# Smallest pair of expert slots last, and inputs stored by partition: an attention and mixture-of-experts layer on eight cores

### What is the reference?

```python
# x: (4, 8192, 1024) f32; all weights f32
Q = elu(x @ Wq.T + bq) + 1;  K = elu(x @ Wk.T + bk) + 1;  V = x @ Wv.T + bv
KV = einsum('bnd,bne->bde', K, V)                    # over all 8192 tokens
Z = einsum('bnd,bd->bn', Q, K.sum(1) + 1e-6)
h = layernorm(x + (einsum('bnd,bde->bne', Q, KV) / Z[..., None]) @ Wo.T + bo)
p = softmax(h @ Wr);  e = argmax(p)                  # 8 experts, one for each token
y = layernorm(h + max(p) * (gelu(h @ W1[e] + b1[e]) @ W2[e] + b2[e]))
```

### Which lines change?

The pair (16, 17), the two smallest slots, goes from fifth to ninth place in `PAIRS`. The host stores `xT`, `xn` and the four attention weights so that what one transfer writes to a partition is contiguous in HBM: 16 KB for a partition of each such 2 MB transfer, where before it was 8 runs of 2 KB (`xT`, `wkT`) or 4 runs of 4 KB (`xn`, the other weights). The layout of `wk_bf` on the chip follows `wkT`. Everything else is as it was.

```diff
--- before.py
+++ after.py
@@ -49,7 +49,7 @@
 NPOS = sum(NT)
 
 
-PAIRS = [(0, 8), (7, 15), (1, 9), (6, 14), (16, 17), (2, 10), (5, 13), (3, 11), (4, 12)]
+PAIRS = [(0, 8), (7, 15), (1, 9), (6, 14), (2, 10), (5, 13), (3, 11), (4, 12), (16, 17)]
 assert sorted(p for pr in PAIRS for p in pr) == list(range(NSLOT))
 
 STEPS = [(0, 0), (0, 1), (1, 0), (0, 2), (1, 1), (0, 3), (1, 2), (1, 3)]
@@ -79,9 +79,9 @@
     def dram(name, shape, dtype=F32, kind="ExternalInput"):
         return nc.dram_tensor(name, shape, dtype, kind=kind).ap()
 
-    xT = dram("xT", [D, S])
-    xn = dram("xn", [S, D])
-    wqT, wkT, wv, woT = (dram(n, [D, D]) for n in ("wqT", "wkT", "wv", "woT"))
+
+    xT, xn = (dram(n, [NBA * 128, DC * TB]) for n in ("xT", "xn"))
+    wqT, wkT, wv, woT = (dram(n, [2 * 128, DC * D // 2]) for n in ("wqT", "wkT", "wv", "woT"))
     bqh = dram("bq", [128, DC])
     boh = dram("bo", [1, D])
     bkh = dram("bk", [1, D])
@@ -345,7 +345,7 @@
                     t.wait_ge(zadd, 2 * (i - 1) + nh + 1)
                 for dc in range(DC):
                     mm = t.matmul(pb[nh][:, :], xt[b % 2][:, dc * TB + tl * 128:dc * TB + tl * 128 + 128],
-                                  wk_bf[:, dc * D + nh * 512:dc * D + nh * 512 + 512],
+                                  wk_bf[:, (nh * DC + dc) * 512:(nh * DC + dc) * 512 + 512],
                                   start=(dc == 0), stop=(dc == DC - 1))
                 mm.then_inc(kmm, 1)
 
@@ -1084,23 +1084,18 @@
 
     def prog_gp(g):
         def cast_w(dst, src, sem, half):
-
-            g.dma_start(dst[:, half * 4 * D:(half + 1) * 4 * D].rearrange("p (c o) -> p c o", c=4),
-                        src[half * 512:(half + 1) * 512, :].rearrange("(c p) o -> p c o", p=128)).then_inc(sem, 16)
+            g.dma_start(dst[:, half * 4 * D:(half + 1) * 4 * D], src[half * 128:(half + 1) * 128, :]).then_inc(sem, 16)
 
         def load_xt(b):
             at_ = b if b < NBA else b - NTB
-            g.dma_start(xt[b % 2][:, :].rearrange("p (c n) -> p c n", c=DC),
-                        xT[:, at_ * TB:(at_ + 1) * TB].rearrange("(c p) n -> p c n", p=128)).then_inc(s_xt[b % 2], 16)
+            g.dma_start(xt[b % 2][:, :], xT[at_ * 128:(at_ + 1) * 128, :]).then_inc(s_xt[b % 2], 16)
 
         def load_xr(b):
             at_ = b if b < NBA else b - NTB
-            g.dma_start(xr[b % 4][:, :].rearrange("p (s d) -> p s d", s=4),
-                        xn[at_ * TB:(at_ + 1) * TB, :].rearrange("(s p) d -> p s d", p=128)).then_inc(s_xr[b % 4], 16)
+            g.dma_start(xr[b % 4][:, :], xn[at_ * 128:(at_ + 1) * 128, :]).then_inc(s_xr[b % 4], 16)
 
         for nh in range(2):
-            g.dma_start(wk_bf[:, :].rearrange("p (c o) -> p c o", c=DC)[:, :, nh * 512:nh * 512 + 512],
-                        wkT[:, nh * 512:nh * 512 + 512].rearrange("(c p) o -> p c o", p=128)).then_inc(s_wk[nh], 16)
+            cast_w(wk_bf, wkT, s_wk[nh], nh)
             load_xt(nh)
         g.memset(neg1[:, :], -1.0).then_inc(s_neg, 1)
         g.memset(ident[:, :], 0.0).then_inc(s_init, 1)
@@ -1262,14 +1257,19 @@
     return out.reshape(E, 8, 4, 128, 2048).transpose(0, 1, 3, 2, 4).reshape(ROWS, 8192)
 
 
+def row_halves(w):
+
+    return np.ascontiguousarray(w.reshape(2, 4, 128, D).transpose(0, 2, 1, 3)).reshape(256, 4 * D)
+
+
 def kernel(L0_attn_x, L0_attn_Wq, L0_attn_bq, L0_attn_Wk, L0_attn_bk,
            L0_attn_Wv, L0_attn_bv, L0_attn_Wo, L0_attn_bo,
            L0_ffn_Wr, L0_ffn_W1, L0_ffn_b1, L0_ffn_W2, L0_ffn_b2):
     c = np.ascontiguousarray
     f = lambda a: np.asarray(a, dtype=np.float32)
     shared = {
-        "wqT": c(f(L0_attn_Wq).T), "wkT": c(f(L0_attn_Wk).T),
-        "wv": c(f(L0_attn_Wv)), "woT": c(f(L0_attn_Wo).T),
+        "wqT": row_halves(f(L0_attn_Wq).T), "wv": row_halves(f(L0_attn_Wv)), "woT": row_halves(f(L0_attn_Wo).T),
+        "wkT": c(f(L0_attn_Wk).T.reshape(DC, 128, 2, 512).transpose(2, 1, 0, 3)).reshape(256, DC * 512),
         "bq": c(f(L0_attn_bq).reshape(DC, 128).T), "bk": f(L0_attn_bk).reshape(1, D),
         "bv": c(f(L0_attn_bv).reshape(DC, 128).T), "bo": f(L0_attn_bo).reshape(1, D),
         "wr": c(f(L0_ffn_Wr).reshape(DC, 128, E).transpose(1, 0, 2).reshape(128, DC * E)),
@@ -1282,7 +1282,9 @@
         h = core % 2
         x = f(L0_attn_x)[core // 2].reshape(2, TOWN, D)
         x = np.concatenate([x[1 - h], x[h]])
-        in_maps.append(dict(shared, xT=c(x.T), xn=x))
+        xT = x.reshape(NBA, TB, DC, 128).transpose(0, 3, 2, 1)
+        xn = x.reshape(NBA, 4, 128, D).transpose(0, 2, 1, 3)
+        in_maps.append(dict(shared, xT=c(xT).reshape(NBA * 128, DC * TB), xn=c(xn).reshape(NBA * 128, 4 * D)))
     res = run_bass_kernel_spmd(build(), in_maps, core_ids=list(range(NCORE)))
     out = np.empty((B, S, D), dtype=np.float32)
     for core in range(NCORE):
```

### What does the profiler show before the change?

One profiled execution on the slowest core, in us unless ns is written; L12 is line 12 of the kernel. 1 busy time (PEld: TensorE's weight loads), 2 busy tenths in 40 slices (PEclk: granted clock), 3 DMA queues, 4 the chain that ended last, 5 costly groups with the idle time before them and its releaser, 6 DMA issues.

```text
span 2318.0 us, 30335 instructions; the slowest of 8 cores (2273.0 to 2318.0 us)
## 1 busy us (share of the span) xinstructions
PE 2100.7 (91%) x12013; PEld 1091.3 (47%) x12157; DVE 650.9 (28%) x1409; ACT 619.7 (27%) x1027; POOL 419.9 (18%) x378
## 2 busy tenths in 40 slices
PE   3999999999999857999798998986999989999997
PEld 1444444444444324545454546453554554644653
DVE  2655445552455640022030040121102103003003
ACT  1222223213556433302223204021330320420410
POOL 3433223320000020001112012031110211201201
PEclk9999999999999978999899999987999999999998
DMA  8688437662554446646875357115563584754720
GB/s 117 82 118 115 58 52 92 91 85 44 74 98 87 77 122 131 110 73 102 176 138 133 73 100 161 33 54 109 109 127 73 105 169 91 152 102 91 161 40 36
DMA packets 79449, 229.49 MB, mean 99 GB/s; under 512 B 18630, under 2 KB 45382, under 8 KB 71120
## 3 DMA queue, kind: packets, MB, share of 16 engines
q0 software_dynamic: 73984, 218.33, 53.4%
q1 hardware_dynamic: 5328, 9.22, 1.2%
HBM read 734.40 MB, written 32.64 MB: 331 GB/s over the span
## 4 chain that ended last, share of the span: by engine, by line
PE 80%; DMA 9%; DVE 4%; issue 3%; ACT 2%; another core or an unknown queue 1%; POOL 0%; POOLq 0%; DVEq 0%; ACTq 0%; SPq 0%
PE pb L595 27%; PE pb L576 24%; PE pb L362 9%; PE pb L347 9%; DMA ring<-wg,widx 7%; PE pb L470 3%; PE pb L438 2%; DMA wk_bf<-wkT 1%; PE pb L524 1%; PE pb L374 1%; PE pb L599 1%; PE pb L554 1%; ACT rq L1006 1%; DVE va L757 1%
## 5 line engine op out<-in xcount | busy, mean ns | idle before, releaser
L576 PE MATMUL pb<-hT,ring 128*128 128x384 bf16 (+6 forms) x4608 | 639.9, 303 | 80.0 <-DMA ring<-wg,widx 51.0
L595 PE MATMUL pb<-ring,h1g 128*128 128x512 bf16 x2874 | 648.8, 381 | 30.1 <-DMA ring<-wg,widx 26.2
L576 PEld LDWEIGHTS pb<-hT,ring 128*128 128x128 bf16 x4608 | 426.9, 101 | 292.3 <-issue 100.3
L1078 ACT ACTIVATE h1g<-pb,b1s 128x384 bf16<-128x384 f32 (+6 forms) x576 | 295.2, 519 | 730.2 <-PE pb L576 700.7
L595 PEld LDWEIGHTS pb<-ring,h1g 128*128 128x128 bf16 x2944 | 283.5, 98 | 366.6 <-issue 42.9
L933 DVE SCALAR_TENSOR_TENSOR vt<-pb,hrow 128x512 f32<-128x512 f32 x92 | 69.1, 751 | 1218.0 <-PE pb L599 1217.3
L1169 POOL DMA_INDIRECT ring<-wg,widx x144 | 143.0, 993 | 1244.9 <-PE pb L595 542.9
L347 PE MATMUL pb<-wk_bf,xt 128*128 128x512 bf16 x1000 | 234.2, 385 | 40.2 <-DMA xt<-xT 31.6
L362 PE MATMUL pb<-phik,xr 128*128 128x512 bf16 x1002 | 228.7, 379 | 1.2
L1136 POOL TENSOR_TENSOR kacc<-kacc,phik 128x1024 f32<-128x1024 f32 x63 | 133.9, 2126 | 293.3 <-DVE phik L631 293.3
L347 PEld LDWEIGHTS pb<-wk_bf,xt 128*128 128x128 bf16 x1024 | 100.2, 99 | 162.1 <-issue 48.4
(11 more groups left out here) (210 smaller groups left out, 898.5 us busy)
## 6 DMA issues: line engine op xcount, KB each, us to landing
xt<-xT POOLq DMA_DIRECT2D x24, 1024.0 KB, 14.3
xr<-xn POOLq DMA_DIRECT2D x24, 1024.0 KB, 18.5
hd<-stg SPq DMA_DIRECT2D x32, 260.0 KB, 2.9
ring<-wg,widx POOLq DMA_INDIRECT x144
wk_bf<-wkT POOLq DMA_DIRECT2D x2, 1024.0 KB, 23.7
wv_bf<-wv POOLq DMA_DIRECT2D x2, 1024.0 KB, 25.8
wo_bf<-woT POOLq DMA_DIRECT2D x2, 1024.0 KB, 26.1
wq_bf<-wqT POOLq DMA_DIRECT2D x2, 1024.0 KB, 26.4
```

The source lines that it names most:

```text
L576: mm = t.matmul(pb[H1BANK[nh % 3]][:, 0:cols[n][x]], ring[gi % RING][:, w:w + 128], hT[:, (c * 2 + x) * T:(c * 2 + x) * T + cols[n][x]], s ...
L595: mm = t.matmul(bank[:, :], h1g[x][:, fk * T + j * 128:fk * T + j * 128 + 128], ring[gi % RING][:, w:w + 512], start=(fk == 0), stop=False)
L1078: s.activation(h1g[x][:, fc * T:fc * T + cols[n][x]], pb[H1BANK[nh % 3]][:, 0:cols[n][x]], AF.Gelu, bias=b1s[(n % 2) * 2 + x][:, fc:fc + 1 ...
```

### What were the times without the change?

| | before |
|---|---|
| median of 3 runs | 2329.92 us (2328.93 to 2442.85) |
| profiled execution, own time / span | 2319.57 us / 2318.0 us (core 0, the slowest) |
| spans of the eight cores | 2273.0 to 2318.0 us |
| PE busy | 2100.7 us (91%) |
| PE weight load / DVE / ACT / POOL busy | 1091.3 / 650.9 / 619.7 / 419.9 us |
| GpSimd's DMA queue | 73984 packets, 218.33 MB, 53.4% of 16 engines |
| packets under 512 B / 2 KB / 8 KB | 18630 / 45382 / 71120 of 79449 |
| chain that ended last | PE 80%, DMA 9%, DVE 4%, issue 3%, ACT 2% |
| expert stage on core 0 | from 857.8 us to the end |

### Did it help?

The kernel now needs 1.4% less time.

The changed kernel took 2290 to 2303 us where the kernel before took 2329 us beside it: ratio 0.9855, 95% interval 0.9807 to 0.9903. Measured once more with more runs on another occasion the ratio was 0.9881 (0.9829 to 0.9933). It is faster, by 1.2 to 1.5%, less than the 1.7% predicted. It scatters by 2 to 5 us between executions of one kernel (standard deviation), by 7 us in the kernel with the gather one step later.

The account below looks back on a forecast made before the run. TensorE (91% busy) was taken to bound the kernel, with gains only where it idles for transfers. Start -8, pair (16, 17) -28 and -5, pair (2, 10) +7, tail -5 sum to -39 us: 2291 us, range 2270 to 2313.

Parts of the forecast that it names:

- the small pair: Pair (16, 17), moved last: 28 us less idle and 5 us less from clock and transposes.
- the tail: From the last matmul to the end of the span, 16.5 us: one tile in place of three saves about 5 us.
- The pair that follows: Pair (2, 10): would look like (1, 9), which also follows a short pair and idles 8.8 us of 185; 7 us more.
- 28 us of idle time: In W1 and W2 of pair (16, 17): of 35 us TensorE idle, about 7 would remain in last place.
- clock and transposes: In pair (16, 17), at a clock of 0.82 before: moving it last would give another 5 us.
- The cushion: Weight groups of pair (2, 10) were loaded while (16, 17) computed little; losing this would cost 7 us.
- The start: Wait before the first matmul, 31.57 us: longer runs at 1.4 times the rate would cut it to about 23, 8 us less.
- Later blocks arrive in time anyway: At the kernel's start: blocks after the first matmul's would not be waited for; no size was given.
- The case on the other side: If slots 16 and 17 held tokens on some core, with the start unchanged, the time would be about 2340 us.

### Why was the prediction wrong in its sum, though right in its direction?

The main cause of the gain is the place of the small pair (16, 17). It falls from 102.4 to 65.3 us in the mean of the eight cores; with the order of the pairs changed alone the mean span fell by 26.3 us (2298.9 to 2272.6), with the layout changed alone by 4.4 us (2297.4 to 2293.0), with both by 31.4. The forecast was 39 us, 2291 us for a kernel at 2329.9: a ratio of 0.983. Measured were 0.9855 (0.9807 to 0.9903) and, again, 0.9881 (0.9829 to 0.9933).

Three steps failed. The sum had nothing for what the pair (6, 14), which now stands ahead of (2, 10), loses (8.1 us); it counted all of the earlier first matmul as gain (8 us, of which 4.4 reached the end); and it took 5 us off the tail, which did not shrink. Two other terms erred to the good side, the small pair by 4 us and the pair (2, 10) by 6, so it is partly luck that the total came as near as it did.

**The small pair (forecast 33 us less, measured 37.1 less).** The mechanism was right. The second slot's weight transfers of a pair (reloads) move nothing here, but they are issued on GpSimd's queue behind the next pair's real loads, and TensorE waited 21.0 us for two of them in W2. With those eight empty reloads taken out, and the small pair left in fifth place, it took 71.6 us while the DMA engines were 0.94 busy in its W2. This agrees with the Trainium skill's "DMA: Bandwidth & Descriptors", section "Two DMAs through the same engine are not ordered", in so far as it says that descriptors within one queue of one DMA engine start in order; that a transfer without bytes also waits its turn is what the runs here add. Of the two parts, 28 us of idle time were forecast to go and 27.2 went (32.6 to 5.4 us in the mean of the cores); clock and transposes were forecast at 5 us, and TensorE's busy time in the pair fell by 10.0 (69.8 to 59.8), at a granted clock of 0.97 in place of 0.84.

**The pair that follows (forecast 7 us more for (2, 10), measured 1.2 more).** The time was sought in the wrong pair. The loss lies one pair earlier, and this is the term that the sum lacked: (6, 14) grew by 8.1 us, 144.8 to 152.9. Its W1 grew by 6.4 us. It now gathers six tiles for its successor where it gathered two empty ones, and issues them ahead of the reload of the fourth W1 group; the wait at that step on core 0 rose from 1.77 to 12.46 us. With the gather issued behind that reload, W1 of (6, 14) fell by 4.7 us and that of (7, 15) and (5, 13), which have the same order of issues, by 7.6 and 4.0; the kernel stood at 0.981 (0.9758 to 0.9862) of before. W2 of (6, 14) grew by 1.8 us, with four more tiles to transpose in it. The reload that W1 of (6, 14) waits for is empty too, as all reloads are with this input (each core's trace has the rows of 64 groups, which the loads for the eight larger pairs account for), so this loss is the mechanism of the small pair once more, which the prediction saw in that pair alone. A kernel that skips all 72 empty reloads was not run. The cushion itself is real, only small: with the small pair's empty reloads gone and that pair still fifth, (2, 10) paid 9.3 us.

**The start (forecast 8 us less, measured 8.0 at the first matmul and 4.4 in the mean span with the layout alone).** The size of the wait was right: 30.3 to 22.3 us. "Later blocks arrive in time anyway" was the false step. The second half of the K weights was waited for longer (3.2 us in place of 1.7 in the mean of the cores), and the expert stage began 6.8 us earlier. Its first two pairs took 4.2 us more together, but with only the order changed they took 1.8 and 6.0 us more in two executions, so that growth may be scatter. Where the rest of the 8 us goes is open.

**The tail (forecast 5 us less, measured none: 16.6 and 16.8 us).** From the end of the last matmul to the issue of the last scatter the time fell from 9.9 to 6.5 us in the mean of the cores, with one tile to norm in place of three, but from that issue to the end of the span it rose from 6.7 to 10.3. The last rows of core 6 after, which ends at 2288.4 us, are:

```profile
2271.16 0.38 PE L599 MATMUL pb<-b_sb,sob 8*128 8x512 bf16 x1
...
2276.45 0.81 DVE L948 TENSOR_SCALAR vt<-vt,bnmv,newton 128x1024 f32<-128x1024 f32 x1
2278.09 0.99 POOL L1184 DMA_INDIRECT y<-vt,tidx  x1 [4.64 <-DVE vt L948]
```

It does not matter for this that the last scatter is empty: on core 0 before, where it was issued at 2311.34 us, it was empty as well (from 2311.6 us on the DMA engines moved only packets under 512 B). What is still open at the end is one instruction of GpSimd, the DRAIN that follows its scatters in the program. In the views by source line of core 0 before, of core 6 after, and of core 1 with the small pair left fifth and its reloads taken out, it took 8.3, 10.3 and 12.0 us (durations in ns, start in us):

```profile
L1248 POOLq DRAIN  x1: 8303/8303/8303, 2309.5 to 2309.5; - x1
L1248 SPq DRAIN  x1: 7/7/7, 2313.6 to 2313.6; - x1
...
L1243 POOLq DRAIN  x1: 10278/10278/10278, 2277.9 to 2277.9; - x1
L1243 SPq DRAIN  x1: 7/7/7, 2280.4 to 2280.4; - x1
...
L1256 POOLq DRAIN  x1: 12003/12003/12003, 2294.5 to 2294.5; - x1
L1256 SPq DRAIN  x1: 7/7/7, 2298.6 to 2298.6; - x1
```

SyncE's row marks the moment when it had seen the last scatter land; from then GpSimd's DRAIN runs on for 4.1, 7.7 and 7.9 us in the mean of the cores. The step that failed is that the tail was priced by its tiles alone: 3.3 us of norm and issue went, and 3.6 us of DRAIN came. Why the DRAIN takes longer in two of these kernels stays open.

**The case on the other side** (slots 16 and 17 filled on some core) did not occur: every core moved the rows of 64 weight groups, and the loads for the eight larger pairs are 64.

Taken together, in the profiled executions and in the mean of the cores: 6.4 us from the start that reach the expert stage, and 37.1 from the small pair, less 8.1 in (6, 14), 7.6 in the first two pairs and 3.4 in the five others, give 24.4 us of TensorE's time, and the whole span 24.0 (2295.0 to 2271.0). That is less than the 31.4 us between the means of many executions; the first two pairs, which took up to 6.0 us more without any change ahead of them or in them, can account for most of it.

### What carries over to other kernels?

Read a queue shared by several kinds of transfers as a list in order of issue: a transfer that moves nothing waits for all the bytes ahead of it, so skip its issue and its wait, or put it where nothing real stands ahead. When a stage is moved, write down what it did for its neighbours and they for it (loads, gathers, transposes), and price each in its new place; here that was 8 us lost of the 37 gained. An earlier start is worth what reaches the end, not what the first wait shows.

### What did the runs show of the hardware that was not expected?

A transfer whose rows are all out of range is not free. It leaves 144 packets under 512 B in the profile (1152 fewer for eight such transfers left out), and it completes only behind the bytes ahead of it in GpSimd's queue.

GpSimd's last DRAIN took 8.3, 10.3 or 12.0 us in three kernels, of which 4.1 to 7.9 us lie behind the landing of the last transfer; every core of a kernel agrees within 0.1 us.

Neighbouring cores (0 and 1, 2 and 3, and so on) end far apart, in every kernel measured here: over 15 executions of the kernel before, the earlier of two neighbours ended 28.2 us before the other in the median, and which one was earlier changed from one execution to the next. After, in the view of the cores:

```profile
core 0: 2283.8 us, clock 0.968
core 1: 2257.8 us, clock 0.976
core 2: 2285.8 us, clock 0.969
core 3: 2260.9 us, clock 0.973
```

In the profiled execution before, the cores that ended early began their first matmul at 29.4 us in the mean and the others at 31.2, and in W1 of the pairs (7, 15), (6, 14) and (5, 13), where TensorE waits for reloads, the late ones took 5.2, 3.1 and 5.7 us more. The late core sets the metric. The Trainium skill's "HBM Reference", section "Specifications (TRN2)", says that the two cores of a pair share the bandwidth of one HBM domain; that fits with the pairs seen here, but sharing alone does not say why one of two should lose nearly each time, and no run here was made with one core idle.

Longer runs in HBM made transfers with a cast from f32 to bf16 quicker: 14.3 to 10.5 us for `xt` (2 KB runs to 16 KB), 18.5 to 16.7 for `xr` (4 KB to 16 KB), for the same 1 MB written.
